# Moving VectorE's side work between the steps of a recurrence, and building distances by difference matrices

### Which function is being tuned?

```python
xn = _layernorm(x)
s = attn(xn)                 # token mixing, projections, then a scan over tokens:
#   sab = S @ kk;  S = S*exp(w) + sab*b + v*k;  y = S @ r
g = _silu(ffn(xn))           # product-key experts:
#   s1, s2 = q1 @ K1.T, q2 @ K2.T;  top 10 of each;  top 10 of the 100 sums
#   h = gelu(x . w_down[expert]) * softmax(vals);  out = sum h * w_up[expert]
return x + s * g
```

### What does the change do?

Seven edits, none of which changes what is computed:

1. `pair_up`'s ten instructions go to four steps: two of the scores to step 8, the other three and the first of the codes to step 9, two of the codes to step 10, two to step 21. Each group now counts on the chain (four more links).
2. `times_first_part` goes from `between` to `beside` in steps 5, 16, 18 and 21, `times_second_part` from `after` to `beside` in step 21.
3. In odd rounds one `a_mixed` goes from `between` to `beside` (step 19).
4. `a_mixed_add` signals `xf_rg` by itself, and `a_round1` projects it (`wr`, `gw1`) before it waits for the rest.
5. `distances` leaves the bank as it stands where the next quarter follows the last one in it, and adds only the difference, `hif16` by `change16` (identity less the identity four columns on): one product in place of two for eight of the twelve quarters (steps 12 to 18).
6. The last `weigh` goes from step 25, `beside`, to step 24, `after`.
7. `UP_ROWS` is shifted: 7, 5, 7, 1, 3, 4, 5 rows in steps 25 to 31 in place of 5, 5, 7, 1, 2, 5, 7, and the rows of step 29 stand ahead of `a_norm_over_channels`.

```diff
-PAIR_UP_AT = 9
+PAIR_UP_AT = {8: ((False, (0, 1)),), 9: ((False, (2, 3, 4)), (True, (0,))), 10: ((True, (1, 2)),), 21: ((True, (3, 4)),)}
-              "weigh": (14, 15, 16, 17, 18, 20, 23, 25),
+              "weigh": (14, 15, 16, 17, 18, 20, 23, 24),
-UP_ROWS = (0, 5, 10, 17, 18, 20, 25, 32)
-LAST_UP_ROWS = (0, 5, 11, 17, 21, 25, 29, 32)
+UP_ROWS = (0, 7, 12, 19, 20, 23, 27, 32)
+LAST_UP_ROWS = (0, 7, 12, 17, 21, 25, 29, 32)
+UP_FIRST_AT = 29
+TIMES_FIRST_EARLY, TIMES_SECOND_EARLY = (5, 16, 18, 21), (21,)
...
+        def follows(quarter):
+            k = FAR_CHUNKS[quarter // PARTS]
+            if quarter == 0 or distance_bank(k) is not distance_bank(FAR_CHUNKS[(quarter - 1) // PARTS]):
+                return False
+            since, till = [sum(DISTANCES_AT[q]) for q in (quarter - 1, quarter)]
+            return not any(since <= at < till and low_bank(low) is distance_bank(k) for low, at in enumerate(LOW_AT))
...
+            ve.tensor_tensor(v(change16, 4, (1, P - 4)), c_("ident", 4, (1, P - 4)), c_("ident", 0, (1, P - 4)), ALU.subtract)
...
-                    if jt == PAIR_UP_AT:
-                        cb.wait()
-                        pair_up(cand, topv, RUNS)
-                        cb.inc(pair_up(candi, topif, RUNS))
+                    for codes, runs in PAIR_UP_AT.get(jt, ()):
+                        if codes:
+                            cb.wait()
+                        cb.inc(pair_up(*((candi, topif) if codes else (cand, topv)), [RUNS[i] for i in runs]))
...
                 for u, k in one_hots_at(turn, jt):
                     if k:
                         one_hots(u, k)
+                    if jt in TIMES_FIRST_EARLY:
+                        times_first_part(u, k)
+                    if jt in TIMES_SECOND_EARLY:
+                        times_second_part(k)
...
             def a_round1(n):
+                pe.wait_ge(s_xf_rg, n + 1)
+                for m in range(HALVES):
+                    project(ps_a0, m * OT, "wr", 0, m * P, P, 256)
+                project(ps_a1, 0, "gw1", 0, 0, 128, 128)
                 pe.wait_ge(s_xf, n + 1)
-                for m in range(HALVES):
-                    project(ps_a0, m * OT, "wr", 0, m * P, P, 256)
                 for m in range(HALVES):
                     project(ps_a0, 256 + m * TOK, "wk", 2, m * P, P, 256)
-                project(ps_a1, 0, "gw1", 0, 0, 128, 128)
...
-                mm(o, hif16[:, :], v(ident16, k * CH + 4 * part, (1, 4), (0, P)), True, False)
-                mm(o, less_one16[:, :], v(iota_e16, 0, (0, 4), (2, P)), False, True).then_inc(s_dist, 1)
+                if follows(quarter):
+                    i = te.matmul(o, hif16[:, :], v(change16, k * CH + 4 * part, (1, 4), (0, P)), start=False, stop=True,
+                                  skip_group_check=True)
+                else:
+                    mm(o, hif16[:, :], v(ident16, k * CH + 4 * part, (1, 4), (0, P)), True, False)
+                    i = mm(o, less_one16[:, :], v(iota_e16, 0, (0, 4), (2, P)), False, True)
+                i.then_inc(s_dist, 1)
...
+                    if turn.experts and turn.jt + j == UP_FIRST_AT:
+                        up_rows_at(turn, UP_FIRST_AT)
```

More of the change, by code:

```diff
@@ L75 @@
 GN_EPS = 0.00064
-DVE_LINKS = (2, 2, 4, 117)
+DVE_LINKS = (2, 2, 4, 121)
 KEYS_AT = {"first_eight": ((0, 0), (2, 0), (4, 0), (6, 0)), "strike_out": ((0, 0), (2, 0), (4, 1), (6, 2)),
@@ L191, in build @@
         ident16 = sb("ident16", P, F16)
+        change16 = sb("change16", P, F16)
         less_one16 = sb("less_one16", SEL, F16)
@@ L367, in build @@
         s_delta = sem("s_delta")
+        s_xf_rg = sem("s_xf_rg")
         s_xf = sem("s_xf")
@@ L1179, in a_mixed_add @@
                 for m in range(HALVES):
-                    ve.tensor_tensor(v(xf_rg, m * OT, *PACKED), v(xf_rg, m * OT, *PACKED), own(xnt, m), ALU.add)
+                    i = ve.tensor_tensor(v(xf_rg, m * OT, *PACKED), v(xf_rg, m * OT, *PACKED), own(xnt, m), ALU.add)
+                i.then_inc(s_xf_rg, 1)
                 ve.tensor_tensor(v(xf, 0, (W2, 3), (1, W2)), v(xf, 0, (W2, 3), (1, W2)),
@@ L1583, in beside @@
                     silu(t - 2)
-                if turn.experts and jt >= J and jt in EXPERTS_AT["weigh"]:
+                if turn.experts and J <= jt < EXPERTS_AT["weigh"][-1] and jt in EXPERTS_AT["weigh"]:
                     weigh(t - 1, EXPERTS_AT["weigh"].index(jt))
@@ L1600, in beside @@
                                 a_mixed(f, m)
+                        if turn.jt:
+                            a_mixed(3, 0)
                     if j == 13:
@@ L1621, in between @@
                 stats_at(turn, j, jt, once, 1)
-                if turn.project and once and j == 3:
+                if turn.project and once and j == 3 and not turn.jt:
                     a_mixed(3, 0)
@@ L1628, in between @@
                 for u, k in one_hots_at(turn, jt):
-                    times_first_part(u, k)
+                    if jt not in TIMES_FIRST_EARLY:
+                        times_first_part(u, k)
             def after(turn, j, jt, once):
@@ L1645, in after @@
                         pick_last_parts(turn.t)
+                if turn.experts and jt == EXPERTS_AT["weigh"][-1]:
+                    weigh(turn.t - 1, NCH - 1)
                 for _, k in one_hots_at(turn, jt):
-                    times_second_part(k)
+                    if jt not in TIMES_SECOND_EARLY:
+                        times_second_part(k)
             for stage in range(3):
@@ L1941, in up_products, with up_rows_at @@
                     i.then_inc(s_up, 1)
+            def up_rows_at(turn, jt):
+                up_rows = UP_ROWS if turn.t < tiles else LAST_UP_ROWS
+                up_products(turn.t - 1, up_rows[jt - UP_AT], up_rows[jt - UP_AT + 1])
             def readout(r, pair, rows):
@@ L2091, in _ @@
                                     down_products(t - 1, unit)
-                            if jt >= UP_AT:
-                                up_rows = UP_ROWS if t < tiles else LAST_UP_ROWS
-                                up_products(t - 1, up_rows[jt - UP_AT], up_rows[jt - UP_AT + 1])
+                            if jt >= UP_AT and jt != UP_FIRST_AT:
+                                up_rows_at(turn, jt)
                         if turn.pick and jt == PICKS_AT:
```

### Where does the old version spend its time?

How to read it: one execution, slowest core, us unless ns; L and a number is a source line. 1 busy time by engine, 2 the same in 40 slices (tenths; PEclk the granted TensorE clock), 3 DMA queues, 4 the chain that set the end, 5 groups by cost and what they waited for, 6 DMA issues and landing times.

```text
span 1216.7 us, 22946 instructions; the slowest of 8 cores (1209.6 to 1216.7 us)
## 1 busy us (share of the span) xinstructions
PE 1035.2 (85%) x7390; PEld 812.2 (67%) x7390; DVE 1035.4 (85%) x3484; ACT 751.8 (62%) x1744; POOL 867.6 (71%) x1160
## 2 busy tenths in 40 slices
PE   2558798998989899989999899989898998988872
PEld 2436676776778677766777677767676676866752
DVE  3877889999999989999999989998999898576348
ACT  1355774876667675876587675777586667764011
POOL 0025789778887789787977788788978799779300
PEclk9666899999999999999999999999999999998977
DMA  9310101010110101010101101010101010012340
GB/s 294 120 41 1 36 21 46 26 37 26 26 46 4 44 16 46 26 42 22 44 26 26 37 10 49 15 42 22 42 25 43 21 34 25 15 39 51 107 135 35
DMA packets 80984, 53.55 MB, mean 44 GB/s; under 512 B 51808, under 2 KB 77536, under 8 KB 80224
## 3 DMA queue, kind: packets, MB, share of 16 engines
q1 hardware_dynamic: 80864, 52.08, 15.0%
HBM read 41.77 MB, written 10.29 MB: 43 GB/s over the span
## 4 chain that ended last, share of the span: by engine, by line
DVE 35%; PE 35%; ACT 10%; POOL 10%; issue 7%; DMA 3%; DVEq 0%; SPq 0%; ACTq 0%; POOLq 0%
PE ps_h L1711 11%; PE ps_a L1711 9%; PE ps_u L1711 7%; PE ps_f L1711 5%; DVE t_kk L1671 4%; DVE ring L1688 4%; DVE ps_u L1677 3%; POOL t_dvk L792 3%; POOL t_dvk L786 3%; POOL zr L761 2%; PE ps_s L1711 2%; DVE pairs L1305 2%; DVE topi L1276 2%; DVE scores L1264 2%; DVE scores L1319 2%
## 5 line engine op out<-in xcount | busy, mean ns | idle before, releaser
L786 POOL TENSOR_TENSOR t_dvk<-ring,decay 128x384 f32<-128x384 f32 x256 | 231.5, 904 | 156.0 <-DVE ring L1688 155.8
L1711 PE MATMUL ps_u<-t_kk,cst 128*128 128x384 f32 x512 | 225.8, 523 | 58.4 <-DVE t_kk L1671 58.1
L1677 DVE TENSOR_TENSOR ps_u<-ps_u,behind 128x384 f32<-128x384 f32 x256 | 142.6, 557 | 95.8 <-PE ps_u L1711 95.4
L761 POOL TENSOR_TENSOR zr<-ring,r_t 128x256 f32<-128x256 f32 x252 | 193.7, 783 | 0.0
L1711 PE MATMUL ps_f<-zr,cst 128*128 128x192 f32 x1024 | 187.4, 331 | 2.2 <-DVE zr L1445 2.2
L792 POOL TENSOR_TENSOR t_dvk<-t_dvk,vk 128x128 f32<-128x128 f32 x256 | 165.2, 645 | 24.8 <-POOL t_dvk L786 0.9
L1711 PEld LDWEIGHTS ps_f<-zr,cst 128*128 128x128 f32 x1024 | 170.5, 191 | 17.2 <-issue 2.5
L893 ACT ACTIVATE oh_a<-iota_e,neg_hi 80x128 f16<-80x128 f16 x512 | 161.8, 387 | 0.0
L1711 PEld LDWEIGHTS ps_u<-t_kk,cst 128*128 128x128 f32 x512 | 84.1, 191 | 110.8 <-DVE t_kk L1671 99.6
L1671 DVE TENSOR_TENSOR t_kk<-ring,ps_k 128x384 f32<-128x384 f32 x256 | 139.8, 546 | 4.0
L1688 DVE TENSOR_TENSOR ring<-ps_u,t_dvk 128x384 f32<-128x384 f32 x256 | 139.5, 545 | 3.3 <-issue 0.5
(11 more groups left out here) (280 smaller groups left out, 2003.9 us busy)
## 6 DMA issues: line engine op xcount, KB each, us to landing
vk<-v_scratch SPq DMA_DIRECT2D x128, 128.0 KB
x_in<-in_x SPq DMA_DIRECT2D x16, 256.0 KB, 3.0
wdown<-in_down SPq DMA_DIRECT2D x1, 4096.0 KB, 26.2
wup<-in_up SPq DMA_DIRECT2D x1, 4096.0 KB, 37.1
wdown<-kept SPq DMA_DIRECT2D x3, 960.0 KB, 10.3
cst<-in_params SPq DMA_DIRECT2D x1, 2651.5 KB, 12.1
kept_v<-xxx SPq DMA_DIRECT2D x16, 128.0 KB, 1.9
kept<-yr SPq DMA_DIRECT2D x30, 64.0 KB, 2.0
```

The lines of the kernel that those rows point to most:

```text
L761: i = gp.tensor_tensor(v(zr, base + (kind - 1) * ZK, (STEPS, OWN), (OT, N), (1, STEPS)), states(STEPS * q, m * HW + (kind - 1) * OWN * N, ...
L786: gp.tensor_tensor(v(t_dvk, 0, *STATE), state_after(j - 1), of_step(decay[turn.par], j), ALU.mult).then_inc(s_pd, 1)
L1677: ve.tensor_tensor(v(ps_u, 0, *STATE), v(ps_u, 0, *STATE), of_step(behind[par], j), ALU.mult).then_inc(s_ub, 1)
L1711: return te.matmul(o, lhs, rhs, start=first, stop=last)
```

### How fast was the old version?

| | |
|---|---|
| time, median of 3 runs (lowest to highest) | 1220.73 us (1216.8 to 1223.56) |
| the profiled execution: its time, its span on the slowest core | 1218.48 us, 1216.7 us |
| spans of the eight cores | 1209.6 to 1216.7 us |
| busy share of the span: PE, DVE, ACT, POOL | 85%, 85%, 62%, 71% |
| chain that ended last: DVE, PE, ACT, POOL | 35%, 35%, 10%, 10% |
| first `t_kk` to last state (core 3) | 80.4 to 1143.2 us |

### What happened to the run time?

The edit saved 1.3% of the run time.

| | before | after |
|---|---|---|
| time, median of 4 runs each, side by side | 1218.82 us | 1202.33 us |
| lowest to highest | 1216.8 to 1223.56 us | 1200.87 to 1202.98 us |
| ratio with its 95% interval | 1 | 0.9869 [0.9845, 0.9894] |
| spans of the eight cores, profiled execution | 1209.6 to 1216.7 us | 1192.3 to 1200.2 us |

It forecast a gain of 20.9 us, 4.4 more than the 16.5 measured; 1.9 of these do not show in the time, because the kernel before took 1218.8 us in this comparison and the forecast started from 1220.7. The direction and the largest term held; the smaller terms did not, and the clock was left out.

What follows compares the result with a forecast made beforehand. The bound was taken to change from step to step among DVE, PE and POOL. Gains of 2.72 us in seven tiles (19.0), plus 1.8 and 0.3, less 0.2, made 20.9; 1197.6 plus 2.2 gave 1199.8 us, range 1189 to 1214.

Steps and rivals of the forecast that it cites:

- the bound of 8.7 us: Per tile, DVE waits at most 132.7 - 124.0 = 8.7 us; no rearranging of DVE's work can bring more.
- Steps 8 to 10: Moving six of pair_up's ten adds out of step 9 gains 1.37 us a tile; bounds 0.6 and 1.41.
- the sign that the prediction named against itself: The forecast is wrong if step 9's gain reappears as a wait of PE in step 11.
- Steps 16 to 18: Dropped distance product and earlier times_first_part gain 0.70 us; PE must deliver step 19's inputs as much sooner; bounds 0.35, 0.80.
- the term of 0.20: Steps 19 to 23: net gain of 0.20 us a tile; bounds a gain of 0.4 and a loss of 1.0.
- 0.41 us of room: Step 23: one times_first_part of 0.41 us between POOL's last operation and the add; at most that gain survives.
- Steps 24 and 25: Moving the last weigh from before step 25's multiplication to step 24's end gains 0.10 us; bounds -0.1 and 0.3.
- Steps 29 to 31: Moving up rows ahead of step 30's sum into step 29 gains 0.35 us, bounds 0 and 0.5; step 31's rows nothing.
- Step 5: times_first_part moves into a gap and the add behind comes sooner: 0.22 us gain in eight tiles; bounds 0 and 0.37.
- The rival: The clock gives it back: a 1.5 us fall in each of 14 rounds costs 18 us, 1218, no change; chance 0.11.
- The first rival: POOL becomes the bound: moved work delays it, step 21 loses 1.0 us in place of 0.20 won, 1211 us; chance 0.20.

Runs made afterwards that it cites:

- z_sooner: The changed kernel with POOL's two vk products of step 4 of each round at step 3, and the first zr of step 5 at step 4: 1197.12 us.
- only_pairs: The kernel before with edit 1 alone, pair_up split over steps 8, 9, 10 and 21: 1216.00 us, ratio 0.998.
- no_21: The changed kernel with its edits in steps 19 to 21 undone (a_mixed, products with w1 and w2, two pair runs): 1202.26 us, ratio 0.986.
- vk_later: The changed kernel with POOL's two vk products of step 4 of each round issued at step 7 instead: 1210.58 us, ratio 0.9933.
- warm: The changed kernel with matmuls that change no result added in PE's gaps at the ends of steps 11, 23 and 24: ratio 0.9822, 1197.1 us by it.

### Why the prediction held, and where it missed

**The sum held in part by luck.** Forecast and measured gains of the steps differ by -0.29 (step 5), +0.06, -0.31, +0.40, -0.30, -0.07 and +0.35 us (29 to 31), in the order of the table, and that leaves -0.16. The sum also went by seven equal tiles; the runs show six, and a last one with 2.4 us. And the bound of 8.7 us on what DVE's rearranging can bring was none: it takes busy time for work, and part of it is waiting for POOL inside DVE's operations (last section); z_sooner won 0.83 us there without touching DVE's work. A small slip, without weight: the ten adds of step 9 end at 664.96, after 4.03 us.

**Steps 8 to 10: right.** 1.37 forecast, 1.43 measured, and only_pairs shows that edit 1 alone makes it. The bound named was the right one: the sum of step 10 starts without idle now. Step 9 is 3.61 us, shorter than the 4.2 forecast, and steps 10 and 11 take 0.55 back. Of that, 0.21 is the sign that the prediction named against itself, a wait of PE in step 11: its gap there grew from 1.18 to 1.40 us.

**Steps 16 to 18: right as a chain, wrong in place.** 0.70 forecast. Measured 0.39 in these steps and 0.41 more in step 19 (0.27, and 0.14 that edit 3 cost there): 0.80. The sentence that PE must deliver step 19's inputs sooner carried more than I gave it: edit 5 is worth 0.94 us on top of the other edits, and without it steps 16 to 19 would be longer than before.

**Steps 19 to 23: the term of 0.20 was -0.11.** Edit 3 cost 0.14, as estimated (0.13). The failing step was that 0.41 us of room would survive in step 23. The runs show that nothing does. From `t_dvk` of step 21 to that of step 23 POOL is the bound. There `is_equal` waits for it, and DVE goes on from `is_equal` to its multiplication, `times_first_part` and the add without a break (0.80 us from its end to the add before, 0.72 after): the 0.41 us were a link of this chain. POOL's second operation waits for `is_equal` in its turn; from `t_dvk` of step 21 to the end of that operation it takes 10.88 us in no_21 (708.78 - 697.90), 10.98 in the changed kernel. POOL's chain was read correctly as unbroken; where it begins to bind was not. vk_later shows that its part in step 20 was waiting for DVE all the same. Edit 4 did on PE what it was to do (the 0.40 us in front of the long run of `ps_a` are gone), but nothing of it reached the steps, and no run undoes it by itself.

**Steps 24 and 25: 0.10 was 0.03,** since PE's sum of step 25 became the late one, and it stands exposed to the falls.

**Steps 29 to 31: 0.35 was 0.70.** In step 30 all of the 0.50 us bracket went: 0.47, near the upper bound. And the rows taken from step 31, priced at nothing because "DVE ends these steps", gave 0.23: DVE's `bv` waits there for a product of PE that stands behind up rows. It starts 0.04 us after that product ends in both kernels (752.06 before, 738.01 after, fifth tile of core 3), and the product comes 0.25 us sooner in the step. The changed kernel's timeline (step 31, core 3):

```profile
738.05 0.29 DVE L1245 TENSOR_TENSOR bv<-v_t,ps_a 128x128 f32<-128x128 f32 x1 [0.48 <-PE ps_a L1735]
```

**Step 5: 0.22 was -0.07.** The add does come sooner, by 0.17 us. But `times_second_part` behind it now runs beside POOL's `zr` and takes 0.74 us in place of 0.50, in front of the next `t_kk`; the prediction left that out. In z_sooner, which takes a part of `zr` out of this step, it takes 0.62, and the step is 0.11 shorter. Core 3, fifth tile, before and after:

```profile
647.51 0.50 DVE L1405 TENSOR_TENSOR oh<-oh_e,w_t 80x512 f16<-80x512 f16 x1
```

```profile
634.74 0.74 DVE L1419 TENSOR_TENSOR oh<-oh_e,w_t 80x512 f16<-80x512 f16 x1
```

**The clock: left out of the sum, and it took back some 0.48 us a tile.** The rival named the mechanism and its price (1.5 us; measured 1.0 to 1.6 in even rounds and 0.65 to 1.4 in odd ones), but as all or nothing, and looked for the falls in steps 11 to 18 alone. Falls at step 12 went from 8 to 11 of 48 even rounds, but falls of 6.8 us from the end of step 24 on or in step 25 from 3 to 16 of 48 odd ones. `warm` takes all of these away on the cores read and comes to 1197.1 us, 2.7 below the forecast. So the sum of steps was 0.16 us a tile too high (2.72 and 0.22 for step 5, against 2.78), and the clock made most of the rest. What decides in which rounds a fall comes stays open; it differs from core to core, with the same gap in front.

**The first rival** was given 0.20. Its mechanism is real (last section), but step 21's moved work delayed POOL's chain by 0.1 us, not by 1.0.

### What carries over to other kernels?

A chain that runs unbroken through an engine need not bind from its first link: look for the link that starts the moment its input comes, and price a saving from there on. Where two engines take turns at a resource and the other one's chain is the bound, moving one's work into its gap won nothing here (step 21); making the other's work in that stretch shorter did. And when a tuned loop is made shorter, read the granted clock round by round: a change can be right in every length and lose over half of its gain to falls, as only_pairs did. Some matmuls without use in TensorE's gaps brought the lost part back here; in the mean tile, so did leaving out the edits of steps 19 to 21, with which one of these gaps had come (no_21).
